# The shift of the keys by their largest value, moved from VectorE to GpSimd

## The chip, the core and the metric

The kernel runs on one core of one Trainium2 chip. The metric is the device time of one execution in microseconds (us). Before the change it is 4103.31 us, the median of three runs (4101.28 to 4112.4). The five engines named below are TensorE (PE, with its weight loads as PEld), VectorE (DVE), ScalarE (ACT), GpSimd (POOL) and SyncE (SP). A row whose engine ends in q, such as POOLq, is the queue of that engine.

## What is computed

Two layers run over 8 images of 256 channels and 64 x 64 pixels. Layer 0 is a deformable convolution after a group norm, added to its input. Layer 1 is a linear attention after a second group norm, added in the same way. The change lies in layer 1, which is, cut to what matters:

```python
def _L1_conv_ref(x, g1, mem_kv, w_qkv, w_out, b_out, g2):
    xn = _rms_norm(x, g1)
    qkv = einsum('oc,bchw->bohw', w_qkv, xn)
    q, k, v = split(qkv, 3, axis=1)        # each [b, 4 heads, 32, 4096 pixels]
    k = concatenate([mk, k], axis=-1)      # 4 memory keys ahead
    v = concatenate([mv, v], axis=-1)
    q = softmax(q, axis=-2) * scale        # over the 32 channels of a head
    k = softmax(k, axis=-1)                # over all pixels
    context = einsum('bhdn,bhen->bhde', k, v)
    out = einsum('bhde,bhdn->bhen', context, q)
    o = einsum('oc,bchw->bohw', w_out, out) + b_out
    return _rms_norm(o, g2)

x = x + _L0_conv_ref(_gn(x), ...)
x = x + _L1_conv_ref(_gn(x), ...)
```

The softmax of the keys is over all pixels, so the largest value of each key channel must be known before the first exponential is taken.

## The kernel before

The eight images go one after the other. For each image the kernel runs the convolution of layer 0 in 16 macro steps and, beside it, the first steps of the next image and the output units of the image before. Then it runs `layer1`, beside which no other work is placed: every engine has its own program, the order in each is the order of the Python code, and engines meet only at semaphores (`wait_ge` and `then_inc`). There is no scheduler.

Layer 1 cuts the 4096 pixels into `NC` = 8 chunks of 512 pixels, four tiles of 128 pixels each. A pixel is a partition and a channel is a column there. It has three stretches:

- The projections: TensorE makes queries, keys and values of a tile (line 1663), and ScalarE copies them to `q_soft` and `kv` (lines 1302 and 1304). VectorE subtracts from each query the largest value of its head and keeps the running largest value of the keys in `kmx`.
- The exponentials: VectorE and TensorE reduce the running maximum to one value per key channel. It comes back over all partitions in `bank[6]`, and VectorE copies it to `kmb` (line 1037). For each chunk n, `ekx[n % 2]` takes the keys less `kmb` (line 1043, "the shift"), ScalarE takes the exponential of it into `ek[n % 2]` (line 1323), and TensorE multiplies that by the values into `bank[7]` (line 1684, "the context"). Beside this, `softened(n)` finishes the softmax of the queries of a chunk on VectorE: a sum (line 1015), a reciprocal (line 1017) and a product with the reciprocals (line 1019, "the product"). ScalarE takes their exponentials ahead of that (line 1313). TensorE transposes the finished queries (line 1675), and ScalarE copies them back (line 1327).
- The end: TensorE adds the memory keys (line 1703), a short chain over VectorE and TensorE makes the matrix `m2` (lines 1054 to 1063), and TensorE starts the output units (line 1529).

In the second stretch the order on VectorE is: copy of `kmb`, then for each chunk n the shift of n and `softened(n + 2)`. The order on ScalarE for each n is: exponential of the keys of n, exponential of the queries of n + 3, copy of the transposed queries of n. The order on TensorE is: context of n, transposes of n + 2. There are two buffers each of `ekx` and `ek`. The shift of n waits for `ek_ready` of chunk n - 2, that is until ScalarE has read the same `ekx`. All of these tiles lie in SBUF as float32; the shift and the product each read two of them.

GpSimd clears a few tiles at the start, takes three maxima over the partitions (lines 502 and 508), and writes one column of ones into `kv` once per image (line 514, `ones_of_v`).

## Time and profile before

| quantity | value |
| --- | --- |
| median of three runs | 4103.31 us |
| time of the profiled execution | 4107.46 us |
| span in that profile | 4105.7 us |
| mean granted TensorE clock | 0.965 of full speed |
| busy PE, DVE, ACT, POOL | 91%, 73%, 59%, 0% |
| chain that ended last | PE 70%, DVE 19%, ACT 6%, issue 4% |

How to read it: the busy shares are averages over the whole span, and the chain says on which engine the end of the span hung. A change in one stretch has to be read from the timeline of that stretch. The profiled execution took 4.15 us more than the median, and 1.76 us more than its own span. An engine's row in a timeline gives start, duration, engine, line, operation, and in brackets how long the engine had been idle and who released it.

### The profile page before, as it was taken

The numbers are of one execution on the slowest core, as the hardware profiler recorded it, in microseconds if no ns is written. First come the engines' busy times: TensorE is split into PE (matmuls) and PEld (weight loads), VectorE is DVE, ScalarE is ACT, GpSimd is POOL, SyncE is SP. The second block draws the span as 40 slices with busy tenths as digits, with TensorE's granted clock in tenths as the row PEclk, the third lists the DMA queues.
The fourth block names the chain that finished last, engine by engine and source line by source line (L and its number), as shares of the span: only waits on it lengthen the run. The fifth ranks groups of instructions, "written<-read, shape, count | busy, mean of one in ns | idle before, by whom it ended". The sixth has DMA issues, their size and how long they took to land.

```text
span 4105.7 us, 86323 instructions
## 1 busy us (share of the span) xinstructions
PE 3722.1 (91%) x34785; PEld 3073.6 (75%) x34785; DVE 2998.4 (73%) x6101; ACT 2412.3 (59%) x5061; POOL 11.9 (0%) x21
## 2 busy tenths in 40 slices
PE   4899979998899988999979999799997999889996
PEld 2688858887588876888758886688866888679974
DVE  7877758777587766877677776787757777576756
ACT  4665556665566546665565665666646656465545
POOL 1000000000000000000000000000000000000000
PEclk9999989999899999999999999999999999899998
DMA  3333205332053320533115331243302433023311
GB/s 131 123 111 103 77 1 167 113 110 75 6 173 109 111 67 24 176 112 106 48 44 168 108 106 39 83 138 116 101 27 99 140 107 98 20 91 94 95 37 42
DMA packets 314305, 379.37 MB, mean 92 GB/s; under 512 B 20142, under 2 KB 251054, under 8 KB 313614
## 3 DMA queue, kind: packets, MB, share of 16 engines
q1 hardware_dynamic: 313898, 373.76, 28.3%
q8 instruction: 278, 4.55, 0.5%
q14 instruction: 129, 1.06, 0.1%
HBM read 304.81 MB, written 68.88 MB: 91 GB/s over the span
## 4 chain that ended last, share of the span: by engine, by line
PE 70%; DVE 19%; ACT 6%; issue 4%; DMA 0%; DVEq 0%; SPq 0%; POOL 0%; ACTq 0%; POOLq 0%
PE bank L1513 30%; PE bank L1560 15%; PE bank L1663 9%; PE bank L1426 5%; PE bank L1484 3%; DVE work L811 2%; PE bank L1492 2%; DVE work L788 2%; PE bank L1651 2%; ACT work L1199 1%; PE bank L1409 1%; DVE x L847 1%; DVE work L694 1%; DVE work L796 1%; ACT work L1159 1%
## 5 line engine op out<-in xcount | busy, mean ns | idle before, releaser
L1513 PE MATMUL bank<-work,wt 128*128 128x256 f16 x13824 | 1724.0, 272 | 2.3 <-DVE work L811 2.3
L1513 PEld LDWEIGHTS bank<-work,wt 128*128 128x128 f16 x13824 | 1327.6, 97 | 132.5 <-DVE work L811 4.5
L811 DVE TENSOR_TENSOR work<-bank,work 128x360 f16<-128x360 f32 (+1 forms) x1536 | 848.2, 552 | 302.8 <-ACT work L1180 295.8
L1180 ACT ACTIVATE work<-bank 128x360 f16<-128x360 f32 (+1 forms) x1536 | 747.2, 487 | 462.0 <-PE bank L1560 438.4
L1560 PE MATMUL bank<-work 128*128 128x180 f16 (+1 forms) x9216 | 1005.0, 246 | 1.8 <-issue 0.8
L1560 PEld LDWEIGHTS bank<-work 128*128 128x128 f16 x9216 | 774.3, 97 | 64.6 <-issue 33.8
L1166 ACT ACTIVATE work<-work 128x512 f16<-128x512 f32 (+1 forms) x640 | 375.4, 587 | 397.6 <-DVE work L788 396.8
L788 DVE SCALAR_TENSOR_TENSOR work<-work,bank 128x512 f32<-128x512 f32 (+1 forms) x640 | 401.5, 627 | 239.6 <-ACT work L1159 229.6
L1159 ACT ACTIVATE work<-bank,small 128x512 f32<-128x512 f32 (+1 forms) x640 | 411.1, 642 | 277.5 <-PE bank L1484 273.5
L796 DVE SCALAR_TENSOR_TENSOR work<-work 128x512 f16<-128x512 f32 (+1 forms) x640 | 405.5, 634 | 50.6 <-ACT work L1166 45.2
L1663 PE MATMUL bank<-wqkvt,work 128*128 128x384 f32 x1024 | 371.2, 518 | 0.0
L1663 PEld LDWEIGHTS bank<-wqkvt,work 128*128 128x128 f32 x1024 | 201.2, 202 | 128.7 <-issue 18.1
L1492 PE MATMUL bank<-vhat,pick_y 128*128 128x128 f16 x2304 | 236.2, 221 | 30.6 <-DVE work L788 30.3
L1484 PE MATMUL bank<-dxw,pick_x 128*128 128x256 f16 x1152 | 233.3, 275 | 4.5 <-ACT work L1159 4.3
L1426 PE MATMUL bank<-work,wofft 128*32 128x504 f16 (+1 forms) x3456 | 233.3, 385 | 0.0
L1492 PEld LDWEIGHTS bank<-vhat,pick_y 128*128 128x128 f16 x2304 | 180.8, 99 | 57.1 <-DVE work L788 42.8
L1302 ACT ACTIVATE work<-bank,c 128x128 f32<-128x128 f32 x256 | 93.6, 366 | 161.8 <-PE bank L1663 161.8
L819 DVE SCALAR_TENSOR_TENSOR x<-bank,wall,x 128x256 f32<-128x256 f32 x256 | 121.9, 476 | 82.5 <-PE bank L1513 82.1
L1529 PE MATMUL bank<-work 128*128 128x256 f32 x512 | 154.2, 433 | 26.2 <-ACT work L1191 22.0
L1426 PEld LDWEIGHTS bank<-work,wofft 128*32 128x32 f16 x3456 | 89.7, 97 | 105.7 <-issue 28.1
L984 DVE TENSOR_REDUCE c<-work 128x16 f32<-128x512 f32 x64 | 43.9, 686 | 150.7 <-ACT work L1304 150.7
L1539 PE MATMUL bank<-ident,work 128*128 128x128 f32 x512 | 84.7, 291 | 74.1 <-DVE x L847 73.0
(160 smaller groups left out, 3423.7 us busy)
## 6 DMA issues: line engine op xcount, KB each, us to landing
work<-xt_scratch SPq DMA_DIRECT2D x1536, 128.0 KB
x<-in_x_dram SPq DMA_DIRECT2D x64, 512.0 KB, 5.4
xt_scratch<-work SPq DMA_DIRECT2D x128, 256.0 KB, 4.0
out_dram<-x SPq DMA_DIRECT2D x64, 512.0 KB, 3.0
work<-in_x_dram SPq DMA_DIRECT2D x56, 512.0 KB, 4.7
work<-in_x_dram SPq DMA_DIRECT2D x42, 640.0 KB, 4.4
work<-in_x_dram SPq DMA_DIRECT2D x14, 576.0 KB, 4.8
work<-in_L_conv_w_conv_dram SPq DMA_DIRECT2D x1, 2304.0 KB, 13.9
```

Source lines behind the costliest of these rows:

```text
L788: nc.vector.scalar_tensor_tensor(a_full[:, 0:n], t_abs[:, 0:n], 1.0, bank[BANK_HY][:, 0:n], ALU.subtract, ALU.mult).then_inc(s("a_full"), 1)
L796: nc.vector.scalar_tensor_tensor(lo, a_full[:, 0:n], 0.0, hi, ALU.max, ALU.subtract).then_inc(s("a_lo"), 1)
L811: nc.vector.tensor_tensor(lo, src, hi, ALU.subtract).then_inc(s("s_lo"), 1)
L1159: nc.scalar.activation(t_abs[:, 0:n], bank[BANK_HX][:, 0:n], ACT.Abs, bias=small[:, 0:1], scale=1.0 / SX).then_inc(s("hx_read"), 1)
L1166: nc.scalar.activation(hi, a_full[:, 0:MP * len(TAPS[f])], ACT.Relu).then_inc(s("a_hi"), 1)
L1180: nc.scalar.activation(hi, src, ACT.Copy).then_inc(s("s_hi"), 1)
L1426: ins = mm(dst[:, :, a0:a1], wofft[:, e, a, :], src[:, :, a0 + dx:a1 + dx], start=e < 4 and (a, b) == (0, 0), stop=e + 4 >= KK * NH and (a ...
L1484: ins = mm(bank[BANK_HX][:, e * MP:(e + 1) * MP], pick_x[:, k, :], dxw[:, m * MP:(m + 1) * MP], start=True, stop=True)
L1492: ins = mm(dst[:, :, y, :], pick_y[:, k, y, :], src[:, :, y, :], start=True, stop=True, skip_group_check=True)
L1513: ins = mm(bank[BANK_O[oh]][:, 0:MP].rearrange("p (u n) -> p u n", u=MB), wt[:, k * NH + half, a, oh * P:(oh + 1) * P], S[par][b][:, half, ...
L1560: ins = mm(dst, xt[:, u, t, a * C + h * P:a * C + (h + 1) * P], src, start=h == 0 and (a, b) == (0, 0), stop=(a, b) == PASSES[-1], skip_gr ...
L1663: ins = mm(bank[t][:, 0:3 * HID], an[n % 2][:, h, t * P:(t + 1) * P], wqkvt[:, h, :], start=h == 0, stop=h == NH - 1)
```

## The change

The eight shifts of an image leave VectorE and become eight `tensor_tensor` instructions of GpSimd, with the same operands, shapes and semaphores. GpSimd issues them in a new function `keys_shifted` behind `ones_of_v`. On VectorE, `softened(2)` to `softened(7)` follow the copy of `kmb` directly. The wait of VectorE for its own copy of `kmb` goes.

```diff
+        def keys_shifted(i):
+
+            pool.wait_ge(s("kmb_copied"), i + 1)
+            for n in range(NC):
+                u = n % 2
+                pool.wait_ge(s(f"ek_ready{u}"), i * (NC // 2) + n // 2 + OPEN)
+                if not isinstance(i, int):
+                    stand(pool)
+                nc.gpsimd.tensor_tensor(ekx[u].rearrange("p (t d) -> p t d", t=4), kv[:, 4 * n:4 * n + 4, 0:HID],
+                                        kmb.rearrange("p (o d) -> p o d", o=1).to_broadcast([P, 4, HID]),
+                                        ALU.subtract).then_inc(s("k_shifted"), 1)
+
         for i in range(ni):
             if i == ni - 1:
                 far_over_all()
             ones_of_v(i)
+            keys_shifted(i)
...
             nc.vector.tensor_copy(kmb, bank[6][:, 0:P]).then_inc(s("kmb_copied"), 1)
-            dve.wait_ge(s("kmb_copied"), i + 1)
-
-            for n in range(NC):
-                u = n % 2
-                dve.wait_ge(s(f"ek_ready{u}"), i * (NC // 2) + n // 2 + OPEN)
-                nc.vector.tensor_tensor(ekx[u].rearrange("p (t d) -> p t d", t=4), kv[:, 4 * n:4 * n + 4, 0:HID],
-                                        kmb.rearrange("p (o d) -> p o d", o=1).to_broadcast([P, 4, HID]),
-                                        ALU.subtract).then_inc(s("k_shifted"), 1)
-                if n + 2 < NC:
-                    softened(n + 2)
+            for n in range(2, NC):
+                softened(n)
```

The same two functions are called in the branch for offsets that reach too far, which these inputs do not take.

The order on VectorE in the exponentials of the first image, before. Line 1037 is the copy of `kmb`, line 1043 the shift, and lines 1015 to 1019 are `softened`:

```order
L1037 COPY work<-bank 128x128
L1043 TENSOR_TENSOR work<-work 128x512
L1015 TENSOR_REDUCE c<-work 128x16
L1017 RECIPROCAL c<-c 128x16
L1019 TENSOR_TENSOR work<-work,c 128x512
L1043 TENSOR_TENSOR work<-work 128x512
L1015 TENSOR_REDUCE c<-work 128x16
L1017 RECIPROCAL c<-c 128x16
L1019 TENSOR_TENSOR work<-work,c 128x512
```

The same place now. Line numbers are 16 higher, so line 1053 is the copy of `kmb`, and lines 1031 to 1035 are `softened`:

```order
L1053 COPY work<-bank 128x128
L1031 TENSOR_REDUCE c<-work 128x16
L1033 RECIPROCAL c<-c 128x16
L1035 TENSOR_TENSOR work<-work,c 128x512
L1031 TENSOR_REDUCE c<-work 128x16
L1033 RECIPROCAL c<-c 128x16
L1035 TENSOR_TENSOR work<-work,c 128x512
```

Each shift has gone from between two `softened`, and nothing else on this engine has moved.

The order on GpSimd from the maxima at the start on, before (line 514 is the column of ones, line 508 the maximum taken during the last image):

```order
L502 ISA wall<-wmax 128x1 [waits wmax_ready] x2
L514 MEMSET work 128x32 [waits gn_sums1] x7
L508 ISA far_red<-far_red 128x1 [waits far_max_ready]
L514 MEMSET work 128x32 [waits gn_sums1]
L297 TENSOR_LOAD far_flag [waits far_flag_ready]
```

The same engine now, first the first image, then the last one (line 525 is the shift):

```order
L514 MEMSET work 128x32 [waits gn_sums1]
L525 ISA
L525 TENSOR_TENSOR work<-work 128x512 [waits ek_ready0,kmb_copied]
L525 TENSOR_TENSOR work<-work 128x512 [waits ek_ready1]
...
L508 ISA [waits far_max_ready]
L508 ISA far_red<-far_red 128x1
L514 MEMSET work 128x32 [waits gn_sums1]
L525 ISA
L525 TENSOR_TENSOR work<-work 128x512 [waits ek_ready0,kmb_copied]
L525 TENSOR_TENSOR work<-work 128x512 [waits ek_ready1]
```

Eight shifts now stand behind each column of ones. An extra instruction without a wait of its own (`L525 ISA`) stands ahead of the first shift of the first and of the last image, and a second one ahead of the maximum of line 508.

## Rows read from the trace of the kernel before

**Rows 1.** The page, part 4: chain that ended last, by engine and line.

```profile
PE 70%; DVE 19%; ACT 6%; issue 4%; DMA 0%; DVEq 0%; SPq 0%; POOL 0%; ACTq 0%; POOLq 0%
```

**Rows 2.** Windows, first image's exponentials: busy us (count) by engine; clock, DMA share, GB/s.

```profile
579.00:586.60 7.60, 2.10 (x7) 1.35 (x7) 7.12 (x16) 3.38 (x6) 0.00 (x0) 0.77 0.00 0
586.60:590.00 3.40, 3.05 (x14) 2.71 (x15) 3.30 (x7) 2.02 (x4) 0.00 (x0) 0.51 0.01 2
590.00:601.00 11.00, 8.80 (x66) 7.24 (x64) 10.65 (x21) 7.59 (x15) 0.00 (x0) 1.00 0.01 1
```

**Rows 3.** Timeline of the first image: copy of the maxima, first shift, first contexts.

```profile
586.36 0.28 DVE L1037 COPY work<-bank 128x128 f32<-128x128 f32 x1
586.67 0.69 DVE L1043 TENSOR_TENSOR work<-work 128x512 f32<-128x512 f32 x1
...
587.40 0.63 ACT L1323 ACTIVATE work<-work 128x512 f32<-128x512 f32 x1 [2.24 <-DVE work L1043]
...
588.18 1.97 PE L1684 MATMUL bank<-work 128*128 128x129 f32 x8 [0.16 <-ACT work L1323]
...
590.42 1.06 PE L1684 MATMUL bank<-work 128*128 128x129 f32 x8
```

**Rows 4.** Timeline of the first image, one chunk of the steady part.

```profile
595.53 0.69 DVE L1043 TENSOR_TENSOR work<-work 128x512 f32<-128x512 f32 x1
595.78 0.42 PEld L1675 LDWEIGHTS bank<-ident,work 128*128 128x128 f32 x4
595.82 0.63 PE L1675 MATMUL bank<-ident,work 128*128 128x128 f32 x4
596.13 0.68 DVE L1015 TENSOR_REDUCE c<-work 128x16 f32<-128x512 f32 x1
596.25 0.63 ACT L1323 ACTIVATE work<-work 128x512 f32<-128x512 f32 x1 [0.58 <-DVE work L1043]
596.78 0.61 ACT L1313 ACTIVATE work<-work 128x512 f32<-128x512 f32 x1
596.85 0.25 DVE L1017 RECIPROCAL c<-c 128x16 f32<-128x16 f32 x1
596.93 0.97 PEld L1684 LDWEIGHTS bank<-work 128*128 128x128 f32 x8 [0.72 <-ACT work L1323]
596.93 1.16 PE L1684 MATMUL bank<-work 128*128 128x129 f32 x8 [0.49 <-ACT work L1323]
597.13 0.69 DVE L1019 TENSOR_TENSOR work<-work,c 128x512 f32<-128x512 f32 x1
597.30 0.58 ACT L1327 ACTIVATE work<-bank 128x512 f32<-128x512 f32 x1
597.75 0.68 DVE L1043 TENSOR_TENSOR work<-work 128x512 f32<-128x512 f32 x1
```

**Rows 5.** Timeline of the first image: last shifts, last exponential, end of the stretch.

```profile
599.96 1.28 DVE L1043 TENSOR_TENSOR work<-work 128x512 f32<-128x512 f32 x2
...
600.67 0.63 ACT L1323 ACTIVATE work<-work 128x512 f32<-128x512 f32 x1 [1.10 <-DVE work L1043]
...
601.21 0.58 ACT L1327 ACTIVATE work<-bank 128x512 f32<-128x512 f32 x1
...
601.69 0.62 ACT L1323 ACTIVATE work<-work 128x512 f32<-128x512 f32 x1
...
603.45 0.48 PE L1703 MATMUL bank<-memv,work 4*128 4x129 f32 x2
```

**Rows 6.** Timeline of GpSimd: memsets and maxima at the start, first column of ones.

```profile
5.13 3.52 POOL L495 MEMSET dxw<- 128x4096 f16 x1
8.58 0.15 POOL L496 MEMSET far_max<- 128x64 f32 x1
12.60 0.26 POOL L502 PARTITION_ALL_REDUCE wall<-wmax  x1
518.06 0.16 POOL L514 MEMSET work<- 128x32 f32 x1 [475.54 <-DVE gst L536]
```

**Rows 7.** Timeline of VectorE: producer of that column's wait; first use of a maximum.

```profile
16.06 0.14 DVE L584 TENSOR_SCALAR wall<-wall 128x1 f32<-128x1 f32 x1
517.75 0.16 DVE L536 TENSOR_TENSOR gst<-gst,mv 128x2 f32<-128x2 f32 x1
```

More of the change, by code:

```diff
@@ L519, in _ @@
             ones_of_v(i)
+            keys_shifted(i)
         with pool.If(some_far(pool)):
             with pool.Fori(0, ni) as k:
-                ones_of_v(k + ni)
+                i = pool.snap(k + ni, min_val=ni, max_val=2 * ni)
+                ones_of_v(i)
+                keys_shifted(i)
     def gn_sums(layer, d, n):
```

## The prediction

> **What bounds the kernel now.** I read the chain that ended last first, then the windows of one image's exponentials, and then the timeline of that stretch. The chain hangs on TensorE for 70% and on VectorE for 19% [rows 1]. The windows show where VectorE's share comes from: from 590 to 601 us VectorE is busy for 10.65 of 11.00 us, TensorE for 8.80 and ScalarE for 7.59, and the DMA engines are idle [rows 2]. So in this stretch VectorE sets the pace, and GpSimd does nothing.
>
> The timeline gives the pace. One shift starts at 595.53 and the next at 597.75, so a chunk takes 2.22 us [rows 4]. On VectorE it is made of the shift (595.53 to 596.13 by starts, 0.60), the sum (596.13 to 596.85, 0.72), the reciprocal (to 597.13, 0.28) and the product (to 597.75, 0.62). The exponential of the keys starts 0.03 us after the shift ends and had waited 0.58 us for it, and the context had waited 0.49 us for the exponential [rows 4]. The other engines need less. ScalarE takes 596.25 to 596.78 to 597.30 by starts and then 0.58, 1.63 us in all. TensorE takes 1.06 us for a context that had nothing to wait for [rows 3] and at most 0.63 for the transposes, of which I take 0.61, 1.67 us in all [rows 4].
>
> At the end of the stretch the last shift is not what is late. The last two shifts run from 599.96 to 601.24, but the last exponential starts at 601.69, behind the exponential of chunk 6 at 600.67 and a copy at 601.21. The memory keys follow at 603.45 [rows 5]. Everything behind that point is a serial chain which the change does not touch, so what is won or lost at 603.45 is won or lost by the image, eight times per execution.
>
> **The change part by part.** VectorE loses eight shifts per image. Left with 0.72 + 0.28 + 0.62 = 1.62 us per chunk, it no longer sets the pace. GpSimd gains eight shifts, and everything depends on how long one takes there, which I call T, and on whether it can run beside VectorE.
>
> T is not in the trace, since GpSimd has run no instruction with inputs [rows 6]. The nearest row is the memset of 4096 columns from 5.13 to the start of the next at 8.58: 3.45 us, 0.84 ns per column for a stream that is only written. For 512 columns one such stream is 0.43 us. The shift has three streams, two read and one written. Lower bound: all three at once and the 0.13 us that a small memset takes above its columns (0.16 less 32 x 0.84 ns, [rows 6]) give 0.56 us. If the two inputs are read one after the other, T is 2 x 0.43 + 0.13 = 0.99 us. If all three streams are serial it is 3 x 0.43 + 0.13 = 1.42 us. Nothing in the rows caps it there, so I keep 1.6 us, a third above the value I take, as the outer end. I take T = 1.2 us, between the second and the third.
>
> The Trainium skill prices this directly: by "GPSIMD Engine Reference", section "Elementwise — side-by-side cycle accounting", an addition of 2048 float32 columns takes 4497 ns on GpSimd, about 2.6 cycles per element at 1.2 GHz. By that an estimate for 512 columns is 1.1 to 1.2 us. No row here shows it.
>
> The first shift of an image becomes later. GpSimd sees VectorE's semaphore late by 518.06 - 517.91 = 0.15 us [rows 6, 7]. The copy of the maxima ends at 586.64 [rows 3], so the first shift runs from about 586.78 to 587.98. The exponential then starts at about 588.03 where it started at 587.40, 0.63 us later. That is a loss if the pace behind it does not make up for it.
>
> Next is the pace of the shifts. GpSimd alone could issue one each 1.2 us, faster than anyone needs. The trace shows no GpSimd instruction beside one of VectorE that reads two tiles, so the two ends are these: they do not hinder each other, or they exclude each other completely. I take the second for the product, which reads `q_soft` and the reciprocals, and the first for the sum and the reciprocal, which read one tile.
>
> The rule behind this choice is in "SBUF — State Buffer", section "Who interferes with whom", of the Trainium skill: a VectorE instruction with two inputs in SBUF contends with a GpSimd instruction that reads SBUF, and a reduction does not. By that rule the whole of the next paragraph holds; without it the pace would be that of the first rival. No row of this case shows either.
>
> With exclusion, shifts and products alternate: shift 0, product 2, shift 1, product 3, up to product 7, shift 6, shift 7. The sum and reciprocal before a product (1.00 us) fit beside a shift (1.2 us). From 586.78 the eight shifts take 8 x 1.2 = 9.6 us, the six products 6 x 0.69 = 4.14 us, and 14 changes of hands 14 x 0.02 = 0.28 us (the gap between two dependent VectorE rows: 597.13 less 596.85 + 0.25 is 0.03, [rows 4]; I use 0.02). The last shift ends at 586.78 + 14.02 = 600.80. One chunk then takes 1.2 + 0.69 + 0.04 = 1.93 us against 2.22, which is above the 1.63 of ScalarE and the 1.67 of TensorE, so these follow without being late. The last exponential starts at 600.85 instead of 601.69 [rows 5]. That is 0.84 us earlier, and the memory keys follow as much earlier. Over eight images the sum is 8 x 0.84 = 6.7 us.
>
> The other edits cost nothing. The wait of VectorE for its own copy goes, 0.02 us, and the sum that now stands there runs beside shift 0. The extra instruction ahead of the first shift of the first and the last image has no wait of its own and stands right behind the column of ones at 518.06. The first shift is needed 68 us later [rows 3, 6], and that idle time covers it. Were the cover gone, the row that bounds such an instruction is the first maximum: it starts at 12.60 and its result is used at 16.06 [rows 6, 7], so at most 3.5 us each, twice. The one ahead of the maximum of line 508 lies in a stretch where nobody waits for GpSimd. No DMA and no queue of SyncE is moved. The wait for `ek_ready` was VectorE's before and is GpSimd's now. Behind it stand only further shifts, and with two buffers the exponential of chunk n - 2 ends before shift n can start at this pace.
>
> Against its own profiled time of 4107.46 us the sum gives 4107.46 - 6.7 = 4100.8. Against the median of the runs, which is 4.15 us lower, it gives 4103.3 - 6.7 = 4096.6 us. I forecast 4097 us.
>
> **The rivals.** *A. The engines do not hinder each other, or T is near 1 us.* Then TensorE becomes the bound. Its first context starts 0.6 us later, at 588.78. It takes 1.97 us there because the clock is at 0.51 of full speed, the level of 1.2 GHz, from 586.6 to 590 [rows 2, 3]. After it come one set of transposes and then seven contexts and five sets of transposes at full speed: 0.61 + 7 x 1.06 + 5 x 0.61 = 11.1 us. The memory keys start at 588.78 + 1.97 + 11.1 = 601.85 instead of 603.45, 1.6 us earlier: 12.8 us in all, 4090.5 us. With exclusion the same bound is met at T = 0.99, since the last shift then ends at 586.78 + 7.92 + 4.14 + 0.28 = 599.12. For it: the one idle engine and the 1.67 us of TensorE. Against it: both instructions read two tiles.
>
> *B. GpSimd becomes the bound and the kernel gets slower.* The place is the same alternation. The point from which it decides is where the last exponential starts after 601.69: 8T + 4.14 + 0.28 = 14.86, T = 1.31 us. At T = 1.42, all streams serial, the last shift ends at 602.56 and the image loses 0.92 us, 7 us in all, 4111 us. At T = 1.6 us it ends at 604.0, the image loses 2.4 us, 19 us in all, 4122 us. For it: three streams on an engine whose write stream alone takes 0.84 ns per column [rows 6]. Against it: only that nothing yet shows all three to be serial.
>
> *C. The change does not take effect,* because the gain of the pace is eaten by the late start. This is the case of a first shift at 0.63 us of loss and a pace near 2.15 us, or of a GpSimd that has to load its code when the first shift is due, which costs at most 7 us in all and leaves the sum at zero: 4103 us. For it: the extra instruction in the order. Against it: 68 us of cover.
>
> **How the numbers follow.** My forecast, exclusion with T between 1.1 and 1.3, has 0.45. Rival A has 0.22, rival B 0.23 (half of it below 1.45 us), rival C 0.10. A run tells about 0.3%, 12.3 us, from no change, that is 1.54 us per image. Faster by more needs T below 1.11 us with exclusion, or rival A nearly whole: 0.18 from A and 0.08 from the edge of my forecast make 0.26. Slower by more needs T above 1.5 us: 0.17, nearly all from B. Within 0.3% remain 0.57. The likeliest case's own range is 4090 to 4104 us. The range of 8 in 10 goes from rival A, 4087 with a little for the median's own scatter, to rival B at 1.6 us less its last part, 4119.
>
> **What would show it.** In the changed kernel's timeline the rows of line 525 give T by the starts of two neighbours and show whether they and the product (line 1035 there) lie beside each other or one behind the other. A product that grows from 0.69 us, or starts late behind its reciprocal, shows exclusion. The starts of line 1323 as it is numbered there give the pace: 1.93 us by me, 1.67 by A, above 2.1 by B. The distance from the copy of the maxima to the memory keys was 603.45 - 586.64 = 16.81 us and should be 16.0. VectorE's busy time falls by 64 x 0.69 us = 44 us, which says nothing of the time. I am wrong if T lies outside 1.1 to 1.3 us, if the products do not wait, or if a shift of the first or last image starts microseconds late.

## The result and the profile after

The changed kernel takes 4070.86 us, the median of four runs (4066.07 to 4078.39). Beside it the kernel before takes 4102.3 us (4096.72 to 4112.4). The ratio is 0.9922, 95% interval 0.9897 to 0.9947: faster by 31.4 us, where 6.7 us was forecast, and outside the range of 4087 to 4119. The profiled execution of the changed kernel has a span of 4076.6 us against 4105.7, so the profiles differ by 29.1 us.

The chain of the changed kernel hardly differs from [rows 1]:

```profile
PE 72%; DVE 18%; ACT 6%; issue 4%; POOL 0%; DVEq 0%; ACTq 0%; POOLq 0%
```

GpSimd is busy for about 106 us and has almost no share in the chain. Such a small shift of shares does not say where 29 us went, so I cut each image at three marks in the timelines: the column of ones on GpSimd, the copy of the maxima, and the reciprocal behind the memory keys. The sums over the eight images are:

| stretch | before, us | changed, us | difference |
| --- | --- | --- | --- |
| start of the program to the first column of ones | 518.06 | 525.99 | +7.9 |
| column of ones to the copy of the maxima | 538.7 | 529.2 | -9.5 |
| copy of the maxima to the reciprocal (the exponentials) | 140.9 | 120.6 | -20.3 |
| reciprocal to `m2` | 19.1 | 19.6 | +0.5 |
| `m2` to the next column of ones, or to the end | 2888.9 | 2881.2 | -7.7 |

Only the third line was in my sum. The first, second and fifth lie in stretches in which not one instruction was moved. The five differences sum to the 29.1 us between the profiles.

**The exponentials.** The views of the changed kernel's timeline that answer to [rows 3 to 5] are of the fourth image here. Line numbers are 8 higher than before on ScalarE and TensorE and 16 higher on VectorE; line 525 is the shift, 1035 the product, 1331 the exponential of the keys, 1692 the context and 1683 the transposes.

```profile
2081.73 0.28 DVE L1053 COPY work<-bank 128x128 f32<-128x128 f32 x1
2082.09 5.50 POOL L525 TENSOR_TENSOR work<-work 128x512 f32<-128x512 f32 x4 [65.40 <-DVE work L1053]
2082.92 0.90 DVE L1035 TENSOR_TENSOR work<-work,c 128x512 f32<-128x512 f32 x1
2083.30 0.63 ACT L1331 ACTIVATE work<-work 128x512 f32<-128x512 f32 x1 [2.77 <-POOL work L525]
2085.49 1.05 DVE L1035 TENSOR_TENSOR work<-work,c 128x512 f32<-128x512 f32 x1
...
2089.17 1.06 PE L1692 MATMUL bank<-work 128*128 128x129 f32 x8
2090.06 0.60 PE L1683 MATMUL bank<-ident,work 128*128 128x128 f32 x4
2090.50 1.06 PE L1692 MATMUL bank<-work 128*128 128x129 f32 x8
2091.04 3.31 POOL L525 TENSOR_TENSOR work<-work 128x512 f32<-128x512 f32 x2 [0.23 <-ACT work L1331]
2091.39 0.60 PE L1683 MATMUL bank<-ident,work 128*128 128x128 f32 x4
2091.83 1.06 PE L1692 MATMUL bank<-work 128*128 128x129 f32 x8
...
2094.38 0.63 ACT L1331 ACTIVATE work<-work 128x512 f32<-128x512 f32 x1 [0.28 <-POOL work L525]
...
2096.37 0.48 PE L1711 MATMUL bank<-memv,work 4*128 4x129 f32 x2
```

Four things stand in these rows. The products at 2082.92 and 2085.49 take 0.90 and 1.05 us instead of 0.69: they start while a shift runs. The last two shifts take 3.31 us, about 1.65 each, although the shortest of the 64 takes 1.18. TensorE starts its contexts at 2089.17, 2090.50 and 2091.83, 1.33 us apart where they were 2.2 us apart, back to back with the transposes. So in the second half of this stretch TensorE is the bound. And the memory keys (line 1711) start at 2096.37, 14.36 us behind the end of the copy of the maxima (2082.01), where it had been 16.81.

```profile
L525 POOL TENSOR_TENSOR work<-work x64: 1177/1630/1706, 594.5 to 4018.3; 128x512 f32<-128x512 f32 x64
```

This is the answer for the line of the shift (shortest, median and longest in ns).

**Around the exponentials.** Windows of the fifth image, from the column of ones to the copy of the maxima, from there to the reciprocal, and from there to the next column of ones. The column behind the five busy times is the granted clock. First the changed kernel:

```profile
2511.45:2576.66 65.21, 53.39 (x201) 34.57 (x201) 37.97 (x87) 39.55 (x95) 0.16 (x1) 0.90 0.00 1
2576.66:2591.83 15.17, 14.00 (x95) 13.34 (x95) 10.47 (x22) 11.14 (x21) 11.73 (x8) 0.76 0.00 1
2591.83:3006.37 414.54, 391.55 (x4038) 333.65 (x4038) 317.82 (x643) 246.96 (x515) 0.00 (x1) 0.99 0.36 115
```

Of the kernel before, the first and the last of these stretches in its fifth image, and the first in its sixth:

```profile
2521.22:2586.39 65.17, 53.34 (x201) 34.52 (x201) 38.02 (x88) 39.55 (x95) 0.15 (x1) 0.90 0.00 1
...
2604.00:3019.85 415.85, 391.66 (x4038) 333.63 (x4038) 318.12 (x643) 247.00 (x515) 0.00 (x1) 0.99 0.36 115
...
3019.85:3088.24 68.39, 56.56 (x201) 36.39 (x201) 38.02 (x88) 39.54 (x95) 0.15 (x1) 0.85 0.00 0
```

The same 201 matmuls take 53.34 us in one image and 56.56 in the next, with a granted clock of 0.90 and of 0.85. By the record of the clock the level of 1.2 GHz lasts 13.3 us in the one and 20.2 us in the other. The kernel before has the long form in five of eight images, the changed kernel in two; the last image lies between in both. That is the 9.5 us. (Where an expectation below speaks of 10.2 and 17.1 us at the low clock in this stretch, read 13.3 and 20.3: there I had laid the record of the clock 10 us off the span. The difference of 7 us is the same. In the last expectation, read 3.3 to 8.2 us for the low clock during the exponentials.)

The stretch behind the exponentials has several lengths as well, and they too stand within one kernel. In the fifth image it takes 415.85 us before and 414.54 changed. The 100th matmul behind the reciprocal starts 26.88 us after it in the one and 25.62 in the other, and from there on the two run alike to 0.1 us. But the third image of the kernel before has 25.64 and 414.62 as well. The low clock lasts 6.8 us behind the reciprocal in all three; its second part starts 13.4 us behind the reciprocal in the first case, and 9.1 and 9.5 in the others. So the 7.7 us too come with the moments at which the clock falls. No experiment sets these moments by themselves, so this is argued and not shown.

**The start.** Timeline of GpSimd in the changed kernel, where [rows 6] has 12.60 for the same line:

```profile
8.94 3.50 POOL L499 MEMSET vhat<- 128x4096 f16 x1
20.82 0.38 POOL L502 PARTITION_ALL_REDUCE wall<-wmax  x1 [8.37 <-issue]
```

GpSimd's first maximum comes 8.2 us later, behind 8.37 us in which the profile shows nothing that it waited for. The weights' scale hangs on it, and everything behind is late.

### The profile page after: what moved, and what is told of

The parts are those of the page before. It is cut to its first block, busy times and chain, and to the rows that moved or that the text cites. A ratio compares the mean times of both kernels' runs of the same rounds, so it can differ in the third digit from the quotient of the medians.

```text
span 4076.6 us, 86329 instructions
## 1 busy us (share of the span) xinstructions
PE 3707.3 (91%) x34785; PEld 3073.8 (75%) x34785; DVE 2962.2 (73%) x6037; ACT 2409.8 (59%) x5061; POOL 106.1 (3%) x85
## 3 DMA queue, kind: packets, MB, share of 16 engines
q14 instruction: 128, 1.05, 0.1%
## 4 chain that ended last, share of the span: by engine, by line
PE 72%; DVE 18%; ACT 6%; issue 4%; POOL 0%; DVEq 0%; ACTq 0%; POOLq 0%
PE bank L1521 30%; PE bank L1568 15%; PE bank L1671 9%; PE bank L1434 5%; DVE work L827 3%; PE bank L1492 2%; PE bank L1500 2%; DVE work L804 2%; PE bank L1692 2%; PE bank L1659 2%; ACT work L1207 1%; PE bank L1417 1%; DVE x L863 1%; DVE work L710 1%; DVE work L812 1%
## 6 DMA issues: line engine op xcount, KB each, us to landing
work<-in_L_conv_w_conv_dram SPq DMA_DIRECT2D x1, 2304.0 KB, 13.4
```

## The experiments

Twelve more runs were made in three groups, those of a group one after the other on the same chip beside the kernel before, whose median there was 4105.7 to 4108.2 us. So ratios are compared, and medians only within a group.

### One column on GpSimd

```diff
             nc.gpsimd.memset(kv[:, :, 2 * HID:2 * HID + 1], 1.0).then_inc(s("v_ones"), 1)
+            if isinstance(i, int):
+                pool.wait_ge(s("const_in"), 16 * N_CONST)
+                nc.gpsimd.tensor_tensor(one_column[:, i:i + 1], small[:, 0:1], small[:, 1:2], ALU.subtract)
```

> The kernel before (VectorE keeps all its shifts) with one GpSimd tensor_tensor of a single column behind each column of ones; nothing reads its output. Theory: any tensor_tensor on GpSimd makes the first maximum over partitions at the start late by about 8 us, as in the changed kernel (20.82 us where it was 12.60). So the first column of ones comes at about 526 us where it was at 518.06, the distance from the copy of the maxima to the reciprocal behind the memory keys stays at 17.6 us, and the time is 8 us above the kernel before, about 4110 us. Rival: the late start belongs to the eight large shifts or was an accident of that one execution; then the first maximum stays at 12.6 us and the time at 4102 us.

Ratio 1.0005 (0.9995 to 1.0014), 4110.4 us. The timeline of GpSimd:

```profile
8.95 3.50 POOL L500 MEMSET vhat<- 128x4096 f16 x1
19.54 0.38 POOL L503 PARTITION_ALL_REDUCE wall<-wmax  x1 [7.09 <-issue]
```

The late first maximum is there with a single column, and the first column of ones comes at 525.41 us. So it belongs to the presence of a `tensor_tensor` on GpSimd beside the maxima, not to the size of the shifts. The price was overrated: the time rose by 2 us and not by 8, and the interval holds no change and at most 6 us. The first column of ones itself scatters, 518.06 and 521.33 us in two profiles of the same kernel before. In the seven profiles with the late maximum it lies at 522.2 to 526.0 us, in the mean 4.4 us above the four with no `tensor_tensor` on GpSimd (518.1 to 521.3).

### Products that read one tile of SBUF

```diff
-                nc.vector.tensor_tensor(query(n), query(n), wide(rs), ALU.mult).then_inc(s("q_ready"), 1)
+                by = wide(bank[3][:, 0:16] if n >= 2 else rs)
+                nc.vector.tensor_tensor(query(n), query(n), by, ALU.mult).then_inc(s("q_ready"), 1)
```

> The changed kernel, but the product of softened(2) to softened(7) takes its second operand from a PSUM bank instead of the reciprocals in SBUF, so these products compute something else; shapes and instruction counts are the same. Theory: a shift and a product exclude each other because both read two tiles of SBUF. With one SBUF input per product every shift takes 1.14 to 1.20 us (64 of 64) and every product its 0.69 us or less, none 0.9 to 1.06. The stretch from the copy of the maxima to the reciprocal behind the memory keys, 15.1 us, falls by at most 0.4 us, because TensorE and not GpSimd paces its second half. Rival: GpSimd is slowed by whatever else is busy (a reduction, ScalarE, TensorE); then the median shift stays at 1.63 us.

Ratio 0.9930 (0.9913 to 0.9946); the changed kernel's 0.9922 lies in that interval. The answer for the line of the shift:

```profile
L525 POOL TENSOR_TENSOR work<-work x64: 1179/1188/1198, 591.1 to 4014.9; 128x512 f32<-128x512 f32 x64
```

All 64 shifts take 1.18 to 1.20 us, and all 64 products 0.69. So exclusion is shown. The shift that GpSimd takes alone costs 1.18 us in the record (1.14 from start to start), and beside a product it is typically 0.46 us longer.

What a meeting costs can be read from the changed kernel's timeline of the fourth image:

```profile
2089.07 0.69 DVE L1035 TENSOR_TENSOR work<-work,c 128x512 f32<-128x512 f32 x1
2089.52 1.29 POOL L525 TENSOR_TENSOR work<-work 128x512 f32<-128x512 f32 x1 [0.32 <-ACT work L1331]
```

The product runs until 2089.76. The shift starts when 0.24 us of it are left, and takes 1.29 us, 0.11 more than alone. Another shift starts at 2085.96, when 0.58 us of a product are left, and takes 0.45 us more than alone. It holds the other way round too: the product at 2085.49 started 0.51 us before the end of a shift and took 0.36 us more. So it is in all 88 meetings of the changed kernel's trace: the instruction that starts second is longer by the time that the first still has to run, less 0.12 to 0.14 us. The two exclude each other fully but for that bit, and 0.46 us is no fixed price: the 48 shifts that meet a product under way lose 0.11 to 0.53 us, as 0.25 to 0.66 us of it are left. The stretch of the exponentials keeps its 15.1 us (120.5 us over eight images, 120.6 changed). So in the changed kernel GpSimd does not set the length of that stretch even with the exclusion.

Here the Trainium skill's rule stands: "SBUF — State Buffer", section "Who interferes with whom", has a VectorE instruction with two SBUF inputs contend with a GpSimd one that reads SBUF, and one with at most one SBUF input not. The trace agrees, with 1.63 us in the median against 1.19. The section calls the contention an exclusive lock and has the order of issue decide who blocks. The trace agrees here too: the later of the two loses the overlap, less 0.12 to 0.14 us. For the shift by itself, the estimate of 1.1 to 1.2 us by "GPSIMD Engine Reference" agrees with 1.14 to 1.19.

### The first shift on VectorE, once and twice

```diff
-            for n in range(NC):
+            for n in range(1, NC):
...
+            nc.vector.tensor_tensor(ekx[0].rearrange("p (t d) -> p t d", t=4), kv[:, 0:4, 0:HID],
+                                    kmb.rearrange("p (o d) -> p o d", o=1).to_broadcast([P, 4, HID]),
+                                    ALU.subtract).then_inc(s("k_shift0"), 1)
             for n in range(2, NC):
                 softened(n)
```

> The changed kernel, but VectorE does the shift of chunk 0 and GpSimd those of chunks 1 to 7. Theory: the 1.3 us between the copy of the maxima and the first exponential of the keys is GpSimd's and lies on the path; with VectorE it is 0.75 us, the first context starts 0.55 us earlier, and the stretch falls from 15.1 to about 14.6 us, 4 us per execution: about 4067 us. Rival: TensorE's low clock until a fixed time sets the end of the stretch, so that an earlier start buys nothing and the time stays at 4071 us.

Ratio 0.9956 (0.9940 to 0.9973), 4090.66 us beside 4108.18: by the ratios about 14 us slower than the changed kernel, where 4 us faster was expected. The two intervals just touch, but the kernel of the section above, run in the same group with the lengths of the changed kernel's stretches, took 4079.50 us. The timeline of the fourth image:

```profile
2084.22 0.28 DVE L1053 COPY work<-bank 128x128 f32<-128x128 f32 x1
2084.54 0.69 DVE L1056 TENSOR_TENSOR work<-work 128x512 f32<-128x512 f32 x1
2084.59 6.52 POOL L525 TENSOR_TENSOR work<-work 128x512 f32<-128x512 f32 x4 [68.58 <-DVE work L1053]
2085.27 0.63 ACT L1339 ACTIVATE work<-work 128x512 f32<-128x512 f32 x1 [2.24 <-DVE work L1056]
```

The windows of the fifth image, cut as above:

```profile
2514.15:2582.54 68.39, 56.56 (x201) 36.39 (x201) 38.01 (x87) 39.61 (x95) 0.16 (x1) 0.85 0.00 1
2582.54:2596.58 14.04, 13.19 (x95) 12.01 (x95) 10.41 (x23) 10.97 (x21) 11.35 (x7) 0.87 0.00 1
2596.58:3012.47 415.89, 391.65 (x4038) 333.65 (x4038) 318.20 (x643) 247.20 (x515) 0.00 (x1) 0.99 0.36 115
```

The mechanism did what was expected, and more. The first exponential starts 0.77 us behind the copy of the maxima, not 1.29, and the exponentials take 14.04 us, 1.1 less than changed. But the stretch ahead takes 68.39 us at a granted clock of 0.85 in six of eight images, and the stretch behind 415.89 instead of 414.54. In this image the gain of 1.1 us became a loss of 3.4 us, and in the third, fourth and sixth one of 3.3 to 3.6. To see whether the early exponential or the placement of the first shift does this, the next kernel does that shift twice.

```diff
+            for e, name in enumerate(("k_twice", "k_shift0")):
+                if e == 1:
+                    dve.wait_ge(s("k_twice"), i + 1)
+                nc.vector.tensor_tensor(ekx[0]...
```

> The kernel with the first shift on VectorE, but VectorE does this shift twice, so the first exponential of the keys comes 0.6 to 0.7 us later; nothing else is changed. Without the doubling the exponentials take 14.04 us, 1.1 us less than in the changed kernel, and yet the execution took 20 us more, because six of eight images ran 17.1 us instead of 10.2 us at the low clock before the exponentials (68.4 against 65.2 us) and took 413.5 instead of 412.2 us behind them. Theory: this clock depends on how an image's length falls against the clock's own changes. With about 0.7 us of added work an image no longer gets the length that it had, the low clock before the exponentials falls back to 10.2 us in most images, and the kernel gets faster by 10 to 20 us although it does more: 4071 to 4080 us. Rival: a first shift on VectorE is itself what costs; then the doubling adds 8 x 0.65 = 5 us: 4096 us.

Ratio 0.9971 (0.9961 to 0.9981), 4093.69 us: near the rival's 4096, far from the 10 to 20 us of gain that I expected. My theory of that run fell. Yet the windows show more than the rival says:

```profile
2515.59:2583.98 68.39, 56.58 (x201) 36.40 (x201) 37.98 (x87) 39.55 (x95) 0.15 (x1) 0.85 0.00 1
2583.98:2600.34 16.36, 14.02 (x95) 12.87 (x95) 13.12 (x24) 11.28 (x21) 9.24 (x7) 0.78 0.00 1
2600.34:3013.95 413.61, 390.07 (x4038) 332.89 (x4038) 317.84 (x643) 246.96 (x515) 0.00 (x1) 1.00 0.36 115
```

The exponentials are 2.3 us longer, and the stretch behind is 2.3 us shorter: 68.39 + 16.36 + 413.61 = 498.36 us from one column of ones to the next, against 498.32 with the shift done once. What this image lost in one stretch it got back in another.

### The kernel before, again

> The kernel before, unchanged, for a second profile of it. In the first one the stretch from the column of ones to the copy of the maxima took 68.3 us in five of eight images (17.1 us of it at the low clock) and 65.2 in two (10.2 us low), and images followed each other after 498.7 or 501.8 us. Theory: which of the two an image gets is not in the code, so the pattern over the images differs in this execution, while the stretch of the exponentials stays at 17.6 us in all of them. Rival: the pattern belongs to the kernel and comes back image by image.

4109.35 us, span 4107.6. The exponentials take 17.60 to 17.61 us in all images. The long form ahead of them falls on images 3, 5, 6 and 7 with intermediate forms on 1, 4 and 8 and the short form on image 2; before, it was 1, 2, 3, 6 and 7. So the pattern is not the kernel's image by image, though its sum is: 540.0 against 538.7 us. The kernel before has long forms in both profiles, and the 9.5 us between it and the changed kernel are more than the two profiles differ. Nor is the changed kernel's sum of 529.2 us a matter of its work alone: the kernel with an early first maximum, shown below, has the same work in this stretch and 535.5 us.

### No shift at all

```diff
-                nc.vector.tensor_tensor(ekx[u].rearrange("p (t d) -> p t d", t=4), kv[:, 4 * n:4 * n + 4, 0:HID],
-                                        kmb.rearrange("p (o d) -> p o d", o=1).to_broadcast([P, 4, HID]),
-                                        ALU.subtract).then_inc(s("k_shifted"), 1)
...
-                nc.scalar.activation(ek[u], ekx[u], ACT.Exp).then_inc(s(f"ek_ready{u}"), 1)
+                nc.scalar.activation(ek[u].rearrange("p (t d) -> p t d", t=4), kv[:, 4 * n:4 * n + 4, 0:HID],
+                                     ACT.Exp).then_inc(s(f"ek_ready{u}"), 1)
```

> The kernel before without any shift of the keys: ScalarE takes the exponential straight from kv, so the keys are not brought below zero first. It gives the length of the exponentials when the shift costs nothing on any engine. Theory: TensorE and ScalarE then set it. TensorE's starts in the changed kernel are 1.33 us apart from context to context, not the 1.67 of the prediction, so the stretch from the copy of the maxima to the reciprocal behind the memory keys takes 13.0 to 13.6 us, against 17.6 before, 15.1 changed and 14.04 with the first shift on VectorE. Rival: TensorE needs 1.67 us per chunk after all and the shifts were never the bound in the changed kernel; then it stays at about 15 us.

One run, 4065.2 us. The timeline of TensorE in the first image:

```profile
594.73 1.06 PE L1681 MATMUL bank<-work 128*128 128x129 f32 x8
595.62 0.60 PE L1672 MATMUL bank<-ident,work 128*128 128x128 f32 x4
596.06 1.06 PE L1681 MATMUL bank<-work 128*128 128x129 f32 x8
```

The windows of the fifth:

```profile
2499.73:2568.00 68.27, 56.45 (x201) 36.44 (x201) 38.00 (x88) 39.60 (x95) 0.16 (x1) 0.85 0.00 1
2568.00:2581.02 13.02, 12.53 (x95) 12.06 (x95) 9.81 (x21) 11.08 (x21) 0.00 (x0) 0.87 0.00 1
2581.02:2994.64 413.62, 389.88 (x4038) 332.70 (x4038) 317.93 (x643) 247.20 (x515) 0.00 (x1) 1.00 0.36 115
```

From context to context TensorE needs 1.33 us (594.73 to 596.06), and the stretch takes 13.0 us in seven of eight images when the shift is free, as expected (14.13 in the last, which has 6.2 instead of 3.4 us of low clock). That is the least that freeing the shift can give here: of 17.6 us, the changed kernel took away 2.5 of the 4.6 that were to be had. But an image lasts 68.27 + 13.02 + 413.62 = 494.91 us, as long as an image of the changed kernel (494.92), although its exponentials are 2.15 us shorter. The lengths of an image from column to column, in five of the kernels without added matmuls:

| kernel | exponentials, us | image lengths 3 to 6, us |
| --- | --- | --- |
| before | 17.6 | 500.4, 498.7, 498.6, 501.9 |
| first shift twice | 16.4 | 498.3, 498.4, 498.4, 498.3 |
| changed | 15.1 | 494.8, 494.9, 494.9, 495.0 |
| first shift on VectorE | 14.0 | 498.5, 498.3, 498.3, 498.3 |
| no shift | 13.0 | 494.9, 494.9, 494.9, 495.0 |

In the four kernels with shorter exponentials these images gather at 494.9 and 498.3 us, in no order of what the exponentials take. It is not a constant of the kernel either: the second image with the first shift on VectorE has 495.0 us, and the first two of the changed kernel have 497.8 and 498.0. The kernel before scatters more, from 498.6 to 502.3. Nor is it the amount of low clock alone: the third and the fifth image of the changed kernel have 30.7 and 27.3 us of it from column to column, and are 494.8 and 494.9 us long. What the rows do show is where the 2.15 us went. Without a shift the fifth image has 20.5 us of low clock ahead of the exponentials, where the changed kernel has 13.3, and takes 3.06 us longer there. So while the clock varies like this, the total does not measure what an edit saved.

### TensorE kept busy at the start of layer 1

```diff
+            def warm(count):
+                for _ in range(count):
+                    mm(bank[4][:, :], wt[:, 0, 0, 0:P], wt[:, 0, :, :].rearrange("p a c -> p (a c)"), start=True, stop=True)
+
+            warm(11)
             pe.wait_ge(s("gn_sums1"), i + 1)
...
+            warm(26)
```

> The kernel before, with 11 and 26 matmuls of 512 columns whose result nobody reads in the two gaps of TensorE at the start of layer 1 (2.67 and 5.9 us idle per image, on both sides of the small matmul of the group means). Theory: the low clock at the start of layer 1 follows these gaps. Without them it is gone (0 us low between the column of ones and the copy of the maxima, where 10.2 or 17.1 us were), and that stretch falls from 65.2 or 68.3 to about 60.5 us in all images. That is 8 x 5 to 8 x 8 = 40 to 60 us: about 4055 us. Rival: the low clock is not tied to idle time of TensorE at this place; then nothing falls and the matmuls add up to 3 us per image, 4125 us.

> The changed kernel with the same 37 matmuls per image. With the clock at the start of layer 1 steady in both, the comparison with the kernel before plus these matmuls gives what the change itself is worth. Theory: 8 x 2.5 = 20 us of the exponentials less 7.5 us of late start, so 12 to 13 us below the kernel before with these matmuls, perhaps 8 us more where the stretch behind the exponentials still takes 412.2 instead of 413.5 us: about 4035 to 4043 us. Rival: the whole 31 us belongs to the move itself; then this kernel is 31 us below the kernel before with the matmuls.

The kernel before with these matmuls takes 4063.22 us, ratio 0.9901 (0.9884 to 0.9917) to the plain kernel before. The changed kernel with them takes 4045.89 us, ratio 0.9856 (0.9839 to 0.9872). Windows of the fifth image, first of the former, then of the latter:

```profile
2498.77:2561.67 62.90, 56.86 (x227) 35.36 (x227) 37.94 (x88) 39.44 (x95) 0.16 (x1) 0.96 0.00 1
2561.67:2579.27 17.60, 14.91 (x95) 12.97 (x95) 14.62 (x29) 11.40 (x21) 0.00 (x0) 0.85 0.01 1
```

```profile
2494.11:2557.00 62.89, 56.85 (x227) 35.35 (x227) 37.94 (x87) 39.49 (x95) 0.15 (x1) 0.95 0.00 1
2557.00:2572.52 15.52, 14.36 (x95) 13.70 (x95) 10.55 (x22) 11.25 (x21) 11.46 (x8) 0.74 0.01 2
```

The stretch ahead of the exponentials takes 62.9 us in the first seven images of both kernels, with a granted clock of 0.95 or 0.96 instead of 0.85 or 0.90; what low clock is left (4 to 6 us) lies at its end. It was expected at 60.5. With this stretch alike in both, the change is worth 4063.22 - 4045.89 = 17.3 us by the medians. The two profiled executions differ by 13.4 us, and the sums over the images say of what: the exponentials 140.8 to 120.0, 20.8 us less; the start 5.7 us more; the stretches behind 1.7 us more. Of the 31 us of the plain comparison, then, some 14 us hang on the clock and not on the work saved. That is an estimate, as the clock is steady in this one stretch only: within the exponentials the images of the changed kernel still take 14.63 to 15.67 us, with 5.4 to 8.2 us of low clock.

### The same with the first shift on VectorE, an early first maximum, and more matmuls

> The changed kernel with a maximum over partitions of a cleared column as GpSimd's first work, the clearing of the first weights' tile moved to VectorE, and the two long memsets of GpSimd put behind the first real maximum. Theory: the 8.2 us that GpSimd needs ahead of its first maximum (12.7 to 20.82 in the changed kernel) is then spent from about 3 us on, beside the loads from memory; the first real maximum comes at 12 to 13 us, the first column of ones at 518 to 519 us where it is at 525.99, and the time falls by 7 to 8 us to about 4063 us. Rival: the late start comes from something else, such as the long memsets, or recurs at the real maximum; then nothing is gained and the time stays at 4071 us.

```diff
+        nc.gpsimd.memset(far_red[:, 2:3], 0.0).then_inc(s("red_zeroed"), 1)
+        pool.wait_ge(s("red_zeroed"), 1)
+        nc.gpsimd.partition_all_reduce(far_red[:, 3:4], far_red[:, 2:3], P, amax)
```

The timeline of GpSimd with this edit:

```profile
3.16 0.10 POOL L494 MEMSET far_red<- 128x1 f32 x1 [2.72 <-issue]
10.46 0.38 POOL L496 PARTITION_ALL_REDUCE far_red<-far_red  x1 [7.21 <-issue]
...
11.14 0.31 POOL L502 PARTITION_ALL_REDUCE wall<-wmax  x1
```

The 7.2 us of nothing now lie from 3.2 to 10.4, and the first real maximum comes at 11.14 us, earlier than in the kernel before. But the ratio is 0.9920 (0.9903 to 0.9936), the same as the changed kernel's: in this profile four images took the long form ahead of the exponentials where the changed kernel had two. With the clock of that stretch held, the edit shows its worth.

> The changed kernel with the 37 matmuls at the start of layer 1 and the first shift on VectorE. With the clock of that start pinned, the first shift on VectorE should be worth what its stretch showed. Theory: the exponentials fall from 15.0 to about 14.1 us in the mean, 5 to 8 us per execution, from 4045.9 to about 4039 us. Rival: moving the first shift costs elsewhere, as the 20 us loss without the matmuls would have it; then 4050 us or more.

> The same and GpSimd's first maximum at its very start, as in the earlier run of that edit, where the first column of ones came at 518.58 us instead of 522 to 526 but the time did not fall. Theory: those 4 to 7 us were real and were hidden there by four images with the longer low clock; here they show: 4 to 6 us less than with the first shift alone, about 4034 us. Rival: the early start is always given back later; then the time equals that of the kernel with the first shift alone.

> The same, with 17 and 5 more of these matmuls in TensorE's gaps just before the exponentials (3.94 us before the transpose of the maxima, 1.3 us behind it). Theory: the low clock during the exponentials (6.8 to 10.2 us per image in all kernels so far) follows these gaps as well. Without it the first contexts take 1.06 instead of 1.97 us, and the stretch falls by 0.5 to 1.5 us per image, 4 to 12 us: about 4026 us. Rival: the low clock only moves behind the stretch and the time stays.

| kernel, each on the changed one with 37 matmuls | median, us | ratio to before (interval) | exponentials, sum of eight |
| --- | --- | --- | --- |
| nothing more | 4045.89 | 0.9856 (0.9839 to 0.9872) | 120.0 |
| first shift on VectorE | 4040.22 | 0.9840 (0.9824 to 0.9856) | 112.9 |
| and first maximum early | 4034.65 | 0.9828 (0.9812 to 0.9845) | 112.9 |
| and 22 more matmuls | 4036.08 | 0.9828 (0.9811 to 0.9844) | 114.7 |

The first shift on VectorE is now a gain in its profile, 7 us in its stretch, though against the first row, of another group, the medians differ by only 5.7 us and the intervals overlap, so the total does not show it by itself. The early maximum is worth 5.6 us (4040.22 to 4034.65, same group), as expected. The last edit brought nothing: the time stayed, as its rival said. But the low clock did not merely move, as the mean granted clock rose from 0.977 to 0.983; in two images it was gone from the exponentials, and they still took 14.03 us. In these images the shifts of GpSimd start 1.60 to 1.62 us apart, each beside a product of VectorE, and no TensorE clock shortens that. The third row is the best version, 1.7% below the kernel before.

## Why the prediction was wrong

*The bound of the stretch was right.* VectorE set 2.22 us per chunk, and taking the shift from it shortened the exponentials in all eight images. What the extra instructions ahead of the first shift would cost was right too: in the first and the last image, where they stand, the first shift started 0.09 us behind the copy of the maxima, and in the others 0.08.

*The length of a shift was right in kind and a little long.* T was taken at 1.2 us and is 1.14 from start to start, 1.18 in the record.

*The first step that failed is the term for the products.* That they exclude each other held, by the 64 shifts that fell from a median of 1.63 us to 1.19 with one-input products. But six products were charged at 0.69 + 0.04 us each, as if each started only when a shift had ended and the next shift only when it had ended. They overlap instead, and a meeting costs the later one what is left of the other, less 0.13 us. In the fourth image the six meetings make the shifts 0.41 us longer in the mean, and two waits for ScalarE add 0.32 and 0.23 us. From the first shift to the end of the last it was to be 14.02 us and is 12.26 (2082.09 to 2094.35). So the last exponential started 12.37 us behind the copy, where 14.21 was forecast.

*The second is the price of TensorE.* It was taken from the durations of rows that overlap, 1.06 + 0.61 = 1.67 us per chunk. From start to start it is 0.89 + 0.44 = 1.33 us, as the rows at 2089.17, 2090.06 and 2090.50 show. That set the cap of rival A at 1.6 us per image, so I allowed no case below 4087 us. With GpSimd's shifts freed of the products the stretch kept its length, so in the changed kernel it was TensorE, and no longer GpSimd, that set how much was gained. The memory keys came 14.36 us behind the copy of the maxima, where I had 16.0 and rival A 15.2. The exponentials gained 2.54 us per image where I had 0.84: 20.3 us, not 6.7.

*The third is the sentence that what is won at 603.45 is won by the image.* The stretches before and behind, in which nothing moved, gave 17.2 us more in the profile. The 9.5 us ahead go with the granted clock, and for the 7.7 us behind that is argued. Nothing in the prediction foresaw them, in size or in sign. The images' lengths show that the total can also keep a gain: 2.15 us less in the exponentials left an image at 494.9 us.

*The fourth is the start.* I bounded the extra instructions that the order shows ahead of the shifts and of line 508. One of the same kind stands ahead of the first maximum in both traces, at 12.49 us before and 12.65 changed, and so was not in my sum. But only in the programs with a `tensor_tensor` on GpSimd does the maximum then come late: by 8.2 us in the changed kernel, and by some 4 us at the first column of ones in the mean over the profiles. What GpSimd does in that time no row shows.

*Of the rivals,* A was the nearer one with its bound on TensorE, for the second half of the stretch, though its "do not hinder each other" is refuted. B did not come true: T stayed under its point of 1.31 us. Nor did C: the first shift was not late. The exponentials of the keys start 1.58 us apart in the mean (2083.30 to 2094.38), against 1.93 by my forecast and 1.67 by A.

*The signs that I named* did not catch this. T lay between 1.1 and 1.3 us, products were stretched, and no shift came late, so by those three I was right, and the time was outside my range. TensorE's pace and the stretches around were not among them.

What stays open is why an image keeps to 494.9 or 498.3 us. The runs show that the low clock ahead of the exponentials was longer where they were shorter than in the changed kernel (20.2 and 20.5 us in the fifth images with the first shift on VectorE and without a shift, against 13.3), and that filling TensorE's gaps at the start of layer 1 frees the lengths (491.2 to 493.1 us in the changed kernel with the matmuls). They don't show which earlier moment decides between the 65.2 and the 68.4 us of the same work.

## What to carry to other kernels

Take the pace of an engine from the starts of its rows, not from their durations, where the rows of a busy engine overlap. When VectorE sheds work to GpSimd, let the later of two meeting two-input instructions wait for what is left of the other (less 0.13 us here, which mostly came to 0.46 us for a 512-column product) instead of charging both in full, and keep the first piece, for which somebody waits, on VectorE. And where a stretch of unchanged work shows two lengths at two granted clocks, compare kernels with that stretch's gaps filled; otherwise a gain of 17 us can show as 31, and 7 us less in a stretch as a loss of 14 us.

## What was not expected of the hardware

A single-column `tensor_tensor` on GpSimd anywhere in the program puts 7.1 us ahead of the first maximum over partitions in which the profile shows nothing; in the seven kernels with this delay at that place it is 7.1 to 8.4 us. It can be put at the start, where it is covered. A VectorE instruction and a GpSimd one that both read two tiles of SBUF exclude each other but for 0.12 to 0.14 us, in all 88 meetings. And 37 matmuls per image whose result nobody reads, placed in gaps of 2.7 and 5.9 us that TensorE had at the start of layer 1, made both kernels faster: by 0.99% the kernel before.
